# Clearing, mask loads and first projections of the second attention placed in the stage that adds the experts' rows

**Profile.** One profiled execution on the slowest core, in us unless ns is written; L12 is line 12 of the kernel. 1 busy time (PEld: TensorE's weight loads), 2 busy tenths in 40 slices (PEclk: granted clock), 3 DMA queues, 4 the chain that ended last, 5 costly groups with the idle time before them and its releaser, 6 DMA issues. The chain is left out here.

```text
span 4797.5 us, 94283 instructions
## 1 busy us (share of the span) xinstructions
PE 4251.3 (89%) x31731; PEld 1790.1 (37%) x31733; DVE 4015.3 (84%) x4557; ACT 3591.4 (75%) x4563; POOL 718.6 (15%) x725
## 2 busy tenths in 40 slices
PE   4899999999999999999999997649999999999687
PEld 2233333333333333333333332435555555555454
DVE  6899999999999999999999998446666666666588
ACT  6899999999999999999999996224444444444121
POOL 1100000000000000000000000324444444444100
PEclk7999999999999999999999997669999999999688
DMA  7311111111111111111111111220000000000000
GB/s 222 106 33 38 38 30 34 38 37 29 35 38 35 29 38 38 34 30 38 38 31 33 38 38 42 84 65 3 2 4 3 3 2 4 3 3 3 1 9 22
DMA packets 83099, 162.53 MB, mean 34 GB/s; under 512 B 19116, under 2 KB 40528, under 8 KB 76276
## 3 DMA queue, kind: packets, MB, share of 16 engines
q1 hardware_dynamic: 80900, 156.35, 14.1%
q0 software_dynamic: 2048, 4.21, 0.3%
HBM read 124.75 MB, written 39.96 MB: 34 GB/s over the span
## 5 line engine op out<-in xcount | busy, mean ns | idle before, releaser
L745 ACT ACTIVATE wave<-ps_steps 128x1024 f32<-128x1024 f32 x2560 | 2488.2, 1458 | 1.1 <-PE ps_steps L701 1.1
L783 DVE SCALAR_TENSOR_TENSOR acc<-wave,acur,acc 128x2048 f32<-128x2048 f32 x1024 | 2409.8, 2353 | 49.8 <-ACT wave L745 13.5
L701 PE MATMUL ps_steps<-mrow,kneg 52*128 52x512 bf16 x5120 | 992.1, 384 | 50.9 <-ACT wave L745 50.9
L701 PE MATMUL ps_steps<-mrow,kst 52*128 52x512 bf16 x5120 | 971.4, 376 | 0.0
L701 PE MATMUL ps_steps<-qst,kneg 52*128 52x512 bf16 x5120 | 971.4, 376 | 0.0
L701 PE MATMUL ps_steps<-qst,kst 52*128 52x512 bf16 x5120 | 971.2, 376 | 0.0
L1617 ACT ACTIVATE pr<-ps_s,nb 128x640 f32<-128x640 f32 (+7 forms) x512 | 375.6, 738 | 547.8 <-DVE nb L1661 546.7
L1637 POOL TENSOR_TENSOR pr<-pr,ri 128x640 f32<-128x640 f32 (+7 forms) x512 | 578.4, 1148 | 665.7 <-DVE ri L1666 665.0
L1661 DVE TENSOR_REDUCE nb<-ps_s 128x1 f32<-128x640 f32 (+7 forms) x512 | 363.9, 752 | 373.6 <-PE ps_s L1503 373.6
L701 PEld LDWEIGHTS ps_steps<-mrow,kneg 52*128 52x128 bf16 x5120 | 245.3, 93 | 1043.0 <-ACT wave L745 1025.2
L733 ACT ACTIVATE wt<-acc 128x2048 f32<-128x2048 f32 x257 | 604.0, 2350 | 3.2 <-DVE acc L783 3.2
(11 more groups left out here) (252 smaller groups left out, 2910.7 us busy)
## 6 DMA issues: line engine op xcount, KB each, us to landing
qst<-qs SPq DMA_DIRECT2D x128, 240.0 KB
qst<-qs SPq DMA_DIRECT2D x128, 160.0 KB
qs<-qp SPq DMA_DIRECT2D x60, 256.0 KB, 3.8
qst<-qs SPq DMA_DIRECT2D x128, 80.0 KB
w<-in_w SPq DMA_DIRECT2D x32, 256.0 KB, 3.0
ks<-kp SPq DMA_DIRECT2D x24, 256.0 KB, 3.5
kst<-ks SPq DMA_DIRECT2D x128, 48.0 KB
kneg<-ks SPq DMA_DIRECT2D x128, 48.0 KB
```

What stands on the lines that cost most here:

```text
L701: last = nc.tensor.matmul(ps[:, slot[m], a, :], k, q, start=start, stop=stop, skip_group_check=True)
L745: nc.scalar.activation(wave[:, f, qh, :, :], ps[:, slot[m], :, :], ACT.Sin, scale=TURN).then_inc(sines, 1)
L783: nc.vector.scalar_tensor_tensor(out=total, in0=wave[:, f], scalar=acur[:, w, f:f + 1], in1=total, op0=ALU.mult, op1=ALU.add).then_inc(sum ...
```

**Starting point.**

| what | value |
|---|---|
| time, median of 3 runs | 4786.15 us (4785.31 to 4790.23) |
| the profiled execution | 4799.35 us, its span 4797.5 us |
| TensorE, VectorE, ScalarE, GpSimd busy | 4251.3, 4015.3, 3591.4, 718.6 us |

**Computes.**

```python
x = x + gb * _L0_ffn_ref(h, ...)              # the experts' rows, gathered back, times the gate
# block 1
h = _layernorm(x, axis=-1) * (1 + ca) + sa
# inside _L1_attn_ref, 16 heads of 64, 1024 tokens, causal:
q = jnp.einsum('bsd,hed->bhse', x, wq)
k = jnp.einsum('bsd,hed->bhse', x, wk)
v = jnp.einsum('bsd,hed->bhse', x, wv)
scores = jnp.einsum('bhse,bhte->bhst', q, k) / scale
scores = jnp.where(causal_mask, NEG, scores)
weights = jax.nn.softmax(scores, axis=-1)
heads = jnp.einsum('bhst,bhte->bhse', weights, v)
return concat @ wo.T
```

**Patch.** The buffers of the second attention are allocated ahead of the merging stage, so that this stage may fill them; `yg` now lives in the first half of `pr`. The clearing of the semaphores moves ahead of the merging stage. Inside that stage the sync queue also loads the projection weights, identity and mask pieces; GpSimd clears the seven buffers; TensorE does the six projections of batch 0 two at a time, through two PSUM banks of their own (`jpsp`), after the transposes of a batch, and then the zeroing of `ps_o`; ScalarE copies the projections out after its normalising of a batch. The attention stage keeps its credits, now with those of the projections among them, and a small Exp ahead of its loop.

```diff
--- before.py
+++ after.py
@@ -1275,11 +1275,14 @@
     with ExitStack() as ctx:
         def sb(n, s, dt=F32):
             return ctx.enter_context(nc.sbuf_tensor(n, s, dt))
-        yg, hn = sb("yg", [P, NT, D]), sb("hn1", [P, 2, TB, D])
+        yg, hn = g.pr[:, 0:2].rearrange("p a h (t d) -> p (a h t) d", d=D), sb("hn1", [P, 2, TB, D])
         st, mv, sd = sb("jst", [P, NT, 6]), sb("jmv", [P, NT, 2]), sb("jsd", [P, 4, NT])
         psT = ctx.enter_context(nc.psum_tensor("jpsT", [P, 4, QB], F32))
...
         y_in = sems(nc, g, *["j_y_in%d" % b for b in range(B)])
         block = ctx.enter_context(nc.Block())
 
@@ -1288,6 +1291,25 @@
             for b in range(B):
                 sp.dma_start(yg[:, TB * b:TB * (b + 1), :],
                              g.OUT[L * b:L * (b + 1)].rearrange("(t p) d -> p t d", p=P)).then_inc(y_in[b], 16)
+                if b == 0:
+                    sp.dma_start(g.wqkv[:], g.src["wqkv1"][0]).then_inc(wqkv_in, 16)
+            for lo in (0, HD1):
+                for half in range(2):
+                    sp.dma_start(g.idm[lo:lo + HD1, half, :], g.src["k_identb"][HD1 * half:HD1 * (half + 1)]).then_inc(const_in, 16)
+                    sp.dma_start(g.msk[lo:lo + HD1, half, :], g.src["k_mask"][HD1 * half:HD1 * (half + 1)]).then_inc(const_in, 16)
+            sp.wait_ge(wqkv_in, 16)
+            sp.wait_ge(const_in, 128)
+
+        @block.gpsimd
+        def _(pool):
+            nc.gpsimd.memset(g.vt[:, 1, :, :], 0.0).then_inc(zeroed, 1)
+            nc.gpsimd.memset(g.pT[0][:], 0.0).then_inc(zeroed, 1)
+            nc.gpsimd.memset(g.pT[1][:], 0.0).then_inc(zeroed, 1)
+            nc.gpsimd.memset(g.pr[:, 2:4, :, :], 0.0).then_inc(zeroed, 1)
+            nc.gpsimd.memset(g.yT[:], 0.0).then_inc(zeroed, 1)
+            nc.gpsimd.memset(g.cT[:], 0.0).then_inc(zeroed, 1)
+            nc.gpsimd.memset(g.wo1[:], 0.0).then_inc(zeroed, 1)
+            pool.wait_ge(zeroed, 7)
 
         @block.vector
         def _(v):
@@ -1332,6 +1354,17 @@
                 nc.scalar.activation(g.hT[:, QB * c:QB * (c + 1)], psT[:, c % 4, :], ACT.Identity, bias=g.mod[:, 1, 0, b:b + 1],
                                      scale=g.mod[:, 1, 1, b:b + 1]).then_inc(moved, 1)
 
+            def take_projection(k):
+
+                act.wait_ge(projected, k + 1)
+                if k < 4:
+                    ins = nc.scalar.activation(g.qk[:, 0, k // 2, QB * (k % 2):QB * (k % 2 + 1)], psp[:, k % 2, :], ACT.Copy,
+                                               scale=float(HD1) ** -0.5 if k < 2 else 1.0)
+                else:
+                    dst = g.vt[:, 0, 4 * (k - 4):4 * (k - 3), :].rearrange("p t d -> p (t d)")
+                    ins = nc.scalar.activation(dst, psp[:, k % 2, :], ACT.Copy)
+                ins.then_inc(taken, 1)
+
             for b in range(B):
                 act.wait_ge(veps, b + 1)
                 ts = slice(TB * b, TB * (b + 1))
@@ -1346,12 +1379,29 @@
                                                scale=sd[:, 2, t:t + 1])
                     if k % 4 == 3:
                         ins.then_inc(normed, 1)
+                if b >= 1:
+                    take_projection(2 * b - 2)
+                    take_projection(2 * b - 1)
             take(NC - 2)
             take(NC - 1)
             act.wait_ge(moved, NC)
 
         @block.tensor
         def _(pe):
+            def project(k):
+
+                if k >= 2:
+                    pe.wait_ge(taken, k - 1)
+                if k < 4:
+                    last = nc.tensor.matmul(psp[:, k % 2, :], g.wqkv[:, k // 2, :], g.hT[:, QB * (k % 2):QB * (k % 2 + 1)],
+                                            start=True, stop=True)
+                else:
+                    for j in range(4):
+                        c = QB * (k - 4) + P * j
+                        last = nc.tensor.matmul(psp[:, k % 2, P * j:P * (j + 1)], g.hT[:, c:c + P], g.wqkv[:, 2, :],
+                                                start=True, stop=True)
+                last.then_inc(projected, 1)
+
             for c in range(NC):
                 b = c // 2
                 pe.wait_ge(normed, c + 1)
@@ -1360,6 +1410,19 @@
                 for k in range(4):
                     last = nc.tensor.transpose(psT[:, c % 4, P * k:P * (k + 1)], hn[:, b % 2, 4 * (c % 2) + k, :], g.ident[:])
                 last.then_inc(turned, 1)
+                if c == 1:
+                    pe.wait_ge(wqkv_in, 16)
+                    pe.wait_ge(moved, 2)
+                if c % 2 == 1 and c < 6:
+                    project(c - 1)
+                    project(c)
+                if c == 5:
+                    pe.wait_ge(zeroed, 2)
+                    for lo in (0, HD1):
+                        last = nc.tensor.matmul(g.ps_o[lo:lo + HD1, :], g.vt[:, 1, 0, lo:lo + HD1], g.pT[0][:, 0, 0, :], start=True,
+                                                stop=False, skip_group_check=True)
+                    last.then_inc(o_cleared, 1)
+            pe.wait_ge(o_cleared, 1)
 
 
 def stage_attention1(nc, g):
@@ -1417,36 +1480,24 @@
     with ExitStack() as ctx:
         def sb(n, s, dt=F32):
             return ctx.enter_context(nc.sbuf_tensor(n, s, dt))
-        wqkv, wo = sb("wqkv", [P, 3, P]), sb("wo1", [P, D])
-        qk = sb("qk", [P, 2, 2, L])
-        vt = sb("vt", [P, 2, TB, P])
-        pr = sb("pr", [P, NP, 2, L])
-        pT = (sb("pt0", [P, 2, 4, QB]), sb("pt1", [P, 2, TB, QB]))
+        wqkv, wo, qk, vt, pr, pT, cT, yT = g.wqkv, g.wo1, g.qk, g.vt, g.pr, g.pT, g.cT, g.yT
         nb, rs, ri = sb("nb", [P, NP, 2]), sb("rs", [P, NP, 2]), sb("ri", [P, NP, 2])
-        cT = sb("cT", [P, 2, QB])
-        yT = sb("yT", [P, T])
-        idm, msk = sb("idm", [P, 2, P], BF16), sb("msk", [P, 2, P], BF16)
-        credit = sb("a_credit", [P, 8])
+        idm, msk = g.idm, g.msk
+        credit = sb("a_credit", [P, 12])
         ps_s = ctx.enter_context(nc.psum_tensor("ps_s", [P, 2, 2, QB], F32))
         ps_t = ctx.enter_context(nc.psum_tensor("ps_t1", [P, 2, 4, P], F32))
-        ps_o = ctx.enter_context(nc.psum_tensor("ps_o", [P, QB], F32))
+        ps_o = g.ps_o
         ps_e = ctx.enter_context(nc.psum_tensor("ps_side", [P, QB], F32))
...
         block = ctx.enter_context(nc.Block())
         PRE = 6
-        ZERO = 7
         EC, NC_, UC, MC, PC, KC = 6, 4, 4, 2, 2, 1
 
         @block.sync
         def _(sp):
-            for lo in LO:
-                for half in range(2):
-                    sp.dma_start(idm[lo:lo + HD1, half, :], g.src["k_identb"][HD1 * half:HD1 * (half + 1)]).then_inc(const_in, 16)
-                    sp.dma_start(msk[lo:lo + HD1, half, :], g.src["k_mask"][HD1 * half:HD1 * (half + 1)]).then_inc(const_in, 16)
-            sp.dma_start(wqkv[:], g.src["wqkv1"][0]).then_inc(wqkv_in, 16)
             with sp.Fori(0, HP) as i:
 
                 sp.wait_ge(side_mm, i * STEPS + (PRE + 9))
@@ -1457,8 +1508,6 @@
 
         @block.tensor
         def _(pe):
-            pe.wait_ge(const_in, 128)
-            pe.wait_ge(zeroed, ZERO)
 
             def project(b, k):
 
@@ -1483,7 +1532,7 @@
                 b, r = step(t)
                 pe.wait_ge(side_done, i * STEPS + (PRE + t))
                 if b == B - 1 and r == 1:
-                    pe.wait_ge(wqkv_in, i * 16 + 32)
+                    pe.wait_ge(wqkv_in, i * 16 + 16)
                 project(b + 1, SLOT[r]).then_inc(side_mm, 1)
 
             def scores(i, t):
@@ -1536,14 +1585,6 @@
                 if p == 3:
                     last.then_inc(products, 1)
 
-            pe.wait_ge(wqkv_in, 16)
-            for hh, lo in enumerate(LO):
-                nc.tensor.matmul(ps_o[lo:lo + HD1, :], vt[:, 1, 0, lo:lo + HD1], pT[0][:, hh, 0, :], start=True, stop=False,
-                                 skip_group_check=True)
-            for k in range(PRE):
-                if k:
-                    pe.wait_ge(side_done, k)
-                project(0, k).then_inc(side_mm, 1)
             with pe.Fori(0, HP) as i:
                 for t in range(STEPS):
                     scores(i, t)
@@ -1598,10 +1639,8 @@
                         k += len(js)
                 ins.then_inc(moved_act, 1)
 
-            act.wait_ge(zeroed, ZERO)
-            for k in range(PRE):
-                act.wait_ge(side_mm, k + 1)
-                take_projection(0, k).then_inc(side_done, 1)
+            act.wait_ge(exped, EC)
+            nc.scalar.activation(credit[:, 11:12], credit[:, 0:1], ACT.Exp).then_inc(loaded, 1)
             with act.Fori(0, HP) as i:
                 for t in range(STEPS):
                     b, q = step(t)
@@ -1626,9 +1665,6 @@
 
         @block.gpsimd
         def _(pool):
-            nc.gpsimd.memset(pT[1][:], 0.0).then_inc(zeroed, 1)
-            nc.gpsimd.memset(vt[:, 1, :, :], 0.0).then_inc(zeroed, 1)
-            pool.wait_ge(zeroed, ZERO)
             with pool.Fori(0, HP) as i:
                 for t in range(STEPS):
                     W = P * (t % TB + 1)
@@ -1639,15 +1675,9 @@
 
```

(50 more changed lines are left out.)

**Outcome.** Faster: a run takes 0.56% less time than it did.

The changed kernel takes 4764.19 us, the median of 5 runs (4759.7 to 4772.46), where the kernel before takes 4790.23 us (5 runs, 4785.31 to 4797.96). The ratio is 0.9944, its 95% interval 0.9932 to 0.9956: 21 to 33 us faster. The profiled execution took 4768.82 us with a span of 4766.7 us. TensorE, VectorE, ScalarE and GpSimd were busy for 4237.4, 4004.7, 3581.7 and 726.2 us. The first three worked 10 to 14 us less than before, VectorE because GpSimd now does its 11.5 us of clears; the rest of what went was time in which they waited.

What follows compares the result with a forecast made beforehand. The first scores were taken to wait for all 33.9 us of serial preparation; 33.9 - 1 (staying) - 2 (semaphores) - 4 (later merging end) = 27 us gained, so 4759 us, 8 times in 10 between 4753 and 4767.

Steps and rivals of the forecast that it cites:

- 33.9 us of preparation: Between merging stage's end and first scores: boundary 2.8, VectorE clearing some 13, zeroing 2, six projections 16 us, all serial.
- about 1 us as staying: Between merging stage and first scores: a boundary without clearing, 0.53 us, and a few small writes remain.
- 1.5 to 2 us on the clearing of the semaphores: Ahead of the merging stage: the clearing moved there costs about 1.5 to 2 us.
- GpSimd's clears to be hidden: In the merging stage: GpSimd's clears, some 19 us, have until the stage's end and cost nothing.
- the way to the other side: In the merging stage: GpSimd's writes slow VectorE's two-input work; the whole gain would go, ending near 4790 us.
- 4 us on TensorE's projections: Merging stage ends about 4 us later; behind the sixth quarter, projections and zeroing, 6.1 us, precede the last two quarters.
- a rise of TensorE's clock: In the busier merging stage: TensorE's clock, at half speed, may rise; 2 or 3 us more come back.

**Why the prediction was right in sum and missed in two terms.**

The main cause of the gain is the serial preparation between the last write of `hT` and the attention's first scores: 33.93 us before, 0.72 us after. It was made of two nearly equal parts. With the projections alone put back, the preparation took 16.25 us and the kernel 4781.21 us, ratio 0.9974 to the kernel before (0.9964 to 0.9983). With the clears and the zeroing of `ps_o` alone put back, it took 16.56 us and the kernel 4779.37 us, ratio 0.9961 (0.9949 to 0.9974). The whole change has 0.9944 (0.9932 to 0.9956). In the traces the stretch from the last scatter of the experts to the first scores went from 75.4 to 45.6 us, 29.8 us less; the medians differ by 26.0 us, and the interval of that difference is 21 to 33.

- The prediction took all 33.9 us of preparation as being on the path and about 1 us as staying. This held: 33.2 us went.
- It put 1.5 to 2 us on the clearing of the semaphores, now ahead of the merging stage. Measured 1.36 us: at the boundary ahead of the merging stage ScalarE's idle time between its last work for the experts and its table load rose from 6.94 to 8.30 us. The term had the right kind and was slightly too large.
- It held GpSimd's clears to be hidden, and named their effect on VectorE only as the way to the other side. This step failed. They did not slow VectorE's two-input work at all: eight gated multiplications took 2.19 us with a clear beside them and 2.19 before, the addition 1.23 and 1.23. What they held up was a single-input operation of 8 columns, the addition of epsilon to the variances, on which ScalarE's square root waits: 1.35 and 0.64 us in place of 0.17. That is 1.65 of the 2.06 us by which the merging stage grew, as it stands on the chain from VectorE to ScalarE. With the clears cut into pieces of 512 columns the two took 0.43 and 0.26 us and the stage fell from 38.11 to 36.77 us; with no clears in it, 0.17 us and 36.45. The reciprocal of 8 columns behind the square root kept its 0.20 us with a clear beside it.
- The Trainium skill, "SBUF — State Buffer", under "Who interferes with whom", states the rule for this: GpSimd has the port pair that is VectorE's second one, an instruction holds it to its end, and on VectorE's side copies and `tensor_scalar` may want it while two-input operations only meet a GpSimd instruction that reads SBUF. By that rule, the traces agree on both counts: the `tensor_scalar` ended when the running clear did, 1.35 us against 0.17, and the two-input operations beside clears, which only write, kept their 2.19 and 1.23 us.
- It put 4 us on TensorE's projections, by 2.07 us each at half clock, of which 6.1 us, the zeroing included, would go ahead of the last two quarters' transposes and hold up the stage's end. This term was mis-sized, and the wait it named did not occur. The projections cost 0.31 us, and on ScalarE: from the start of its last normalising to the last write of `hT` it took 5.16 us before, 5.16 with the projections alone put back, and 5.47 with them in the stage, as ScalarE copies the last two of them out in between. The last 0.10 us of the 2.06 lie between the first read and VectorE's first multiplication (4.16 us before, 4.26 after).
- Much more work for TensorE in that place would have been free. With every projection and the zeroing done twice, 5.8 us went ahead of the last two quarters' transposes, and the 5.47 us stayed, for ScalarE normalises the batch and copies two projections before it takes the transposed quarters. That kernel's stage took 39.75 us, 1.64 more than the changed one's, because of the first pair of projections: 5.89 us there, 3.75 with the change. ScalarE waited for it ahead of a square root, and VectorE waited for the root, 1.92 us in place of 0.28.
- The prediction named a rise of TensorE's clock as 2 or 3 us that might come back. The clock did rise, and only with the projections in the stage: the first pair took 3.75 us, the others 2.04, and the zeroing 1.08 in place of 1.98; with the projections taken out, the granted clock stayed at 0.50 and the zeroing at 1.98 us. But no run shows time gained by it. In the kernel with the clears in pieces the third pair ran mostly at half clock, 3.52 us, and the stage lost nothing (5.46 us from the last normalising on); the doubled second pair, 3.60 us at full clock, cost nothing either. A stage with the projections in it and the clock low throughout was not measured.
- The two misses partly cancel within the stage: 4 us were reckoned for it and 2.06 measured, 1.65 of them from a source that had been left out. The total, 4759 us against 4764.19, agrees better than its parts do, and that is in part luck: 27 us of gain were forecast, the stretch around the change gave 29.8, and the medians differ by 26.0. Of the 5 us by which the time was missed, 4 are those by which the kernel before was slower beside the change (4790.23 us) than in the three runs that the prediction counted from (4786.15).

What stays open: the rest of the program does not run to the microsecond. Between the two profiled executions, the work ahead of the last scatter took 4.4 us longer and the work behind the first scores 5.4 us less, with the same instructions; in the four kernels that were tried beside them the latter part took 1548.4 to 1555.3 us, against 1556.0 before. The granted clock over the attention's loop read 0.98 before and 0.99 after. No experiment isolated this, and the gain is therefore only known to some 6 us either way.

**What to carry to other kernels.**

Between two stages that meet at a boundary, add up what stands between the last result of the one and the first real work of the other: here 33.2 of 33.9 us could be moved into a stage in which two engines were waiting, and each half of it was worth its own length in the traces, 15.5 and 15.8 us. When a filler engine is put beside a critical one, look at the critical chain's smallest operations as well as its longest ones; an operation of 0.17 us waited for the rest of a 7 us clear, and cutting the clears into pieces of half a microsecond took most of that away. Extra work on an engine that waits costs only what the next engine has to wait for it, so follow each piece to the instruction that needs it: 5.8 us of TensorE's time were free at the stage's end, while 2.1 us more in the first pair cost 1.6. And reckon such work at both clocks, as the work itself may raise the clock (a pair of projections took 3.75 us, the next 2.04).

**What was not expected of the hardware.**

- VectorE's `tensor_scalar` of 8 columns had to wait until the clear that GpSimd had under way was over (1.35 us against 0.17), while VectorE's two-input operations, its reciprocal of 8 columns (0.20 us), its statistics (1.64 us for eight, 1.64 and 1.65 before) and its own clears (3.47 us beside GpSimd's 6.92 and alone) did not notice it.
- TensorE's granted clock rose to full speed between the first and the second pair of projections and was back at half speed by the stage's last transposes (0.65 us for the seventh quarter, 1.12 for the eighth). TensorE had been busy for 0.86 of the 3 us before it fell, at full clock still, and for 9.5 of the 11 us before those. In the kernel with the clears in pieces it fell earlier, at about 3204 us, inside the third pair, and was back at full speed from about 3207 us.
- The clearing of the semaphores with its barrier costs 1.36 us at one boundary; a boundary without it was 0.53 us on VectorE at the attention's end, and 0.44 us on ScalarE in front of the attention of the changed kernel.
